# Message passing on 313 edge tiles: one-hots 14 nodes wide, moved on three nodes per tile, in place of 32 nodes wide

### What does this kernel compute?

```python
s_j = silu(x[src][:, 384:] @ W1 + b1) @ W3 + b3
edge_basis = rbf(r) * cutoff(r) @ W2 + b2
s1, s2, s3 = split(s_j * edge_basis)
v_msg = v_j * s1 + s3 * edge_attr
x = x + segment_sum(concat(v_msg, s2), dst)          # first pass over the edges
# per node: U, V, norm, gates (h) from the new x, then
msg = concat(v * s1, dot + s3)[src]
x = x + segment_sum(msg, dst)                        # second pass over the edges
out = layernorm(x0 + x)
```

### Which lines change?

Each tile t of a group gets a window of its own, `WINDOW_NODES` = 14 nodes wide, that starts `WINDOW_STEP` = 3 nodes further on per tile (3 x 0 to 3 x 5; 18 for the seventh tile of the last group). `window_at` holds that start; it is subtracted from the receivers once, so that `rel_c` counts from the window. The receivers' one-hots are written into the window only, at their place in a 32-wide buffer that is cleared once at the start; the matmuls that read them (`add_up`) are 32 wide as before. The keys are 10 x 14 = 140 in place of 320; the count matmul writes 14 columns of each of 10 blocks of a PSUM bank, and `add_counts` adds 29 columns per block (32 for the last group). `base` is one lower than the lowest receiver, and table and sum rows are shifted by `NODE_SHIFT` = 18. The run-time check is made per tile, for both ends of its window. The tile of padding alone (the 314th) is neither gathered nor multiplied nor counted.

```diff
-    EXTRA = -(-N // SPAN)
+    EXTRA = -(-(N + NODE_SHIFT) // WINDOW_NODES)
+    HOT_PITCH = 4 * SPAN + WINDOW_STEP
+    COUNTED = WINDOW_STEP * (GROUP - 1) + WINDOW_NODES
-    KEYS = NW * SPAN
+    KEYS = NW * WINDOW_NODES
...
+        hot_flat = r_rad.cut(2 * WIDE * HOT_PITCH).rearrange("p (b e) -> p b e", b=2)
+        hot = hot_flat[:, :, 0:WIDE * 4 * SPAN].rearrange("p b (t k m) -> p b t k m", t=WIDE, k=4)
+        hot_windows = hot_flat.rearrange("p b (t e) -> p b t e", t=WIDE)[:, :, :, 0:4 * SPAN].rearrange(
+            "p b t (k m) -> p b t k m", k=4)[:, :, :, :, 0:WINDOW_NODES]
...
+        def tiles_in(i):
+            return min(2, NT - 2 * i)
...
-                for j in range(2):
+                for j in range(tiles_in(i)):
                     g.indirect_dma_start(
...
+            for k in range(GROUP):
+                v.memset(window_at[:, k:k + GROUP * (NCOL // GROUP - 1) + 1:GROUP], float(WINDOW_STEP * k)).then_inc(S["window_at_set"], 1)
+            dve.wait_ge(S["window_at_set"], GROUP)
+            v.memset(window_at[:, GROUP * LG:NCOL], float(WINDOW_STEP * GROUP)).then_inc(S["window_at_set"], 1)
+            v.memset(hot_flat, 0.0).then_inc(S["hot_cleared"], 1)
...
-            v.tensor_copy(columns(dst_c[:, :]), turned(0)).then_inc(S["edges_taken"], 1)
+            dve.wait_ge(S["window_at_set"], GROUP + 1)
+            v.tensor_tensor(columns(dst_c[:, :]), turned(0), columns(window_at[:, :]), ALU.subtract).then_inc(S["edges_taken"], 1)
...
-            then(v.tensor_reduce(top_f[:, 0:NG], by_group(bank[1][0:1, 0:NCOL]), AX.X, ALU.max))
...
-            then(v.tensor_tensor(top_f[:, 0:NG], top_f[:, 0:NG], base_f, ALU.subtract))
+            then(v.tensor_tensor(tile_base.rearrange("p (n i) -> p n i", i=GROUP), by_group(window_at[0:1, :]),
+                                 base_f.unsqueeze(2).to_broadcast((1, NG, GROUP)), ALU.add))
+            v.tensor_tensor(top_f[:, 0:NG * GROUP], bank[1][0:1, 0:NG * GROUP], tile_base, ALU.subtract).then_inc(S["dve_step"], 1)
+            steps[0] += 1
+            then(v.scalar_tensor_tensor(out=top_f[:, NG * GROUP:2 * NG * GROUP], in0=tile_base, scalar=float(WINDOW_NODES - 2),
+                                        in1=bank[0][0:1, 0:NG * GROUP], op0=ALU.add, op1=ALU.subtract))
             then(v.tensor_reduce(widest, top_f, AX.X, ALU.max))
...
-                v.tensor_tensor(hot[:, b, 0:T, 1:4, :], hot[:, b, 0:T, 0:1, :].to_broadcast((P, T, 3, SPAN)),
-                                ea_c[:, :, t].rearrange("p k j -> p j k").unsqueeze(3).to_broadcast((P, T, 3, SPAN)),
+                v.tensor_tensor(hot_windows[:, b, 0:T, 1:4, :], hot_windows[:, b, 0:T, 0:1, :].to_broadcast((P, T, 3, WINDOW_NODES)),
+                                ea_c[:, :, t].rearrange("p k j -> p j k").unsqueeze(3).to_broadcast((P, T, 3, WINDOW_NODES)),
                                 ALU.mult).then_inc(L["hot_made"], 1)
...
-                v.tensor_tensor(into, into, bank[6][:, 0:KEYS].rearrange("p (s d) -> p s d", s=NW), ALU.add
+                wide = SPAN if n == LG - 1 else COUNTED
+                into = counts[:, :, bass.ds(at, wide)]
+                v.tensor_tensor(into, into, counted_nodes[:, :, 0:wide], ALU.add
...
-                    last = mm(bank[6][:, 0:KEYS], src_hot[:, n % 2, :, t], key_hot[:, n % 2, t, :],
+                    at = WINDOW_STEP * t
+                    last = mm(counted_nodes[:, :, at:at + WINDOW_NODES], src_hot[:, n % 2, :, t],
+                              key_hot[:, n % 2, t, :].rearrange("p (s d) -> p s d", s=NW),
```

101 lines of the change are left out of this document (56 added, 45 removed).

### What did one profiled run look like?

The page is one execution under the profiler, slowest core; times in us unless marked ns, Lnnn a source line. Parts: engine busy times, 40 slices in busy tenths (PEclk is TensorE's granted clock), DMA queues, the critical chain, the costliest instruction groups (busy, mean ns, idle before and its releaser), DMA issues.

```text
span 519.7 us, 14474 instructions
## 1 busy us (share of the span) xinstructions
PE 455.2 (88%) x5181; PEld 289.5 (56%) x5181; DVE 446.5 (86%) x773; ACT 445.6 (86%) x841; POOL 354.6 (68%) x376
## 2 busy tenths in 40 slices
PE   4948788879998998989979998898998898889995
PEld 3434445446654655655645565465565565568783
DVE  6789899999999999999999999999998988821192
ACT  3549998988999999899999999899999989958452
POOL 8837777777777777777777777777777777830200
PEclk9976999999999999999999999999999999999998
DMA  8797888888888888888888988888888888610022
GB/s 236 263 346 236 264 254 265 268 273 260 269 274 254 272 277 273 261 264 255 251 252 277 283 266 270 257 272 262 256 255 249 289 257 257 211 47 1 3 103 101
DMA packets 46687, 123.18 MB, mean 237 GB/s; under 512 B 9441, under 2 KB 22309, under 8 KB 46605
## 3 DMA queue, kind: packets, MB, share of 16 engines
q0 software_dynamic: 25120, 102.91, 63.9%
q1 hardware_dynamic: 17245, 13.33, 8.3%
q10 hardware_dynamic: 4240, 5.90, 3.4%
HBM read 110.11 MB, written 12.00 MB: 235 GB/s over the span
## 4 chain that ended last, share of the span: by engine, by line
POOL 32%; PE 25%; issue 15%; DVE 12%; DMA 11%; ACT 2%; DVEq 0%; SPq 0%; ACTq 0%; POOLq 0%
POOL side L604 24%; POOL work L604 9%; DMA side<-node_table,src_c 8%; PE psum L1563 7%; DVE side L1133 4%; PE psum L1454 3%; PE psum L1416 3%; DVE side L1130 2%; PE psum L1428 2%; PE psum L1448 2%; PE psum L1349 2%; DMA w<-in_L_gnn_W 1%; PE psum L1474 1%; PE psum L1492 1%; DMA node_table<-work 1%
## 5 line engine op out<-in xcount | busy, mean ns | idle before, releaser
L604 POOL DMA_INDIRECT side<-node_table,src_c x234 | 233.6, 998 | 71.3 <-issue 67.7
L743 ACT ACTIVATE side<-key_no,less_key 128x320 bf16<-128x320 f32 x314 | 160.6, 566 | 0.4
L752 ACT ACTIVATE scratch<-side,one_f 128x640 bf16<-128x640 bf16 x157 | 129.5, 825 | 0.0
L1448 PE MATMUL psum<-side,scratch 128*32 128x512 f32 x468 | 123.1, 605 | 1.2 <-DVE side L1133 1.2
L1133 DVE TENSOR_TENSOR side<-side,psum 128x768 f32<-128x768 f32 x117 | 110.6, 945 | 0.0
L604 POOL DMA_INDIRECT work<-node_table,src_c x80 | 84.6, 1058 | 31.5 <-issue 29.3
L1416 PE MATMUL psum<-w2s,scratch 128*128 128x384 bf16 x314 | 79.1, 335 | 28.2 <-DVE side L1133 22.5
L1454 PE MATMUL psum<-side,scratch 128*32 128x128 f32 x1404 | 98.4, 275 | 0.0
L1130 DVE TENSOR_TENSOR side<-side,psum 128x512 f32<-128x512 f32 x117 | 79.6, 680 | 15.1 <-DMA side<-node_table,src_c 14.8
L1454 PEld LDWEIGHTS psum<-side,scratch 128*32 128x32 f32 x1404 | 71.1, 109 | 0.0
L1428 PE MATMUL psum<-scratch 128*128 128x320 bf16 x314 | 65.4, 318 | 0.0
(11 more groups left out here) (224 smaller groups left out, 781.9 us busy)
## 6 DMA issues: line engine op xcount, KB each, us to landing
side<-node_table,src_c POOLq DMA_INDIRECT x234
sum_rows<-stage SPq DMA_DIRECT2D x208, 16.0 KB
sum_rows<-zeros_bf SPq DMA_DIRECT2D x3, 896.0 KB, 8.2
node_table<-work ACTq DMA_DIRECT2D x8, 320.0 KB, 5.0
scratch<-sum_rows SPq DMA_DIRECT2D x10, 256.0 KB, 4.3
out<-xw SPq DMA_DIRECT2D x9, 256.0 KB
xw<-in_x ACTq DMA_DIRECT2D x2, 768.0 KB, 11.7
work<-node_table,src_c POOLq DMA_INDIRECT x80
```

What stands on the lines that cost most here:

```text
L604: g.indirect_dma_start(out=rows[i % SLOT_PAIRS][:, j, :], out_offset=None, in_=node_table, in_offset=bass.IndirectOffsetOnAxis(ap=src_c[:, ...
L743: a.activation(key_off[:, b, j, :], key_no[:, :], ACT.Abs, bias=less_key[:, t:t + 1]).then_inc(L["key_off_made"], 1)
L752: a.activation(key_hot[:, n % 2, t:t + 2, :], key_off[:, b, :, :], ACT.Relu, bias=one_f[:, :], scale=-1.0).then_inc(L["key_hot_made"], 1)
L1448: mm(bank[b][j * SPAN:(j + 1) * SPAN, :], hot[:, n % 2, t + j, 0, :], rows[s][:, j, 0:4 * C], start=first, stop=True, skip_group_check=True)
```

### How long did it take before?

| what | us |
|---|---|
| median of 3 runs | 520.38 |
| lowest, highest run | 519.41, 523.2 |
| span of the profiled execution | 519.7 |
| GpSimd's gathers in it, first start to last end | 35.65 to 449.25 |
| first matmul of the end (L1563) | 457.49 |
| busy: PE, VectorE, ScalarE, GpSimd | 455.2, 446.5, 445.6, 354.6 |

### Faster or slower?

The kernel now needs 1.1% less time.

The changed kernel took 518.27 us in the median of four runs (513.84 to 524.06) beside 521.52 for the kernel before: a ratio of 0.9886, 95% interval 0.984 to 0.9932. Run again with more runs it took 515.85 beside 523.1, 0.9868 (0.9819 to 0.9917). So it is faster by 1.1 to 1.3%, some 6 to 7 us.

The account below looks back on a forecast made before the run. GpSimd, issuing gathers without a pause, was taken as the bound. One-hots -4.4, tile of padding -2.1 and the rest 0 make -6.5 us: 513.2 for the profiled span of 519.7, 513.9 for the median, range 509 to 518.5.

Parts of the forecast that it names:

- Keys and counts: ScalarE's keys 92 us less, TensorE's counts at most 26 less, all beside the gathers: nothing gained in itself.
- What the one-hots do to the gathers: In the loop, shorter L1107 and L1110 hold gathers for less time: 4.4 us saved, between 1.7 and 6.0.
- what it needs must be free 0.13 us after its start: In the loop, a gather stands still if a two-input VectorE step runs 0.13 us after its start.
- d x d / 2.5: Average cost to gathers, coming every 1.25 us, of a VectorE step of length d: 12.0 us for L1110 before.
- the other 14.6 us, drawn anew, 2 us either way: Gather stretching not from L1107 or L1110: drawn anew as VectorE's steps shift, 2 us allowed either way.
- The tile of padding: At the loop's end, leaving out the last tile starts L1563 2.1 us sooner (1.3 to 2.8).
- one tile saves 0.5: TensorE's last add-up at the loop's end: 1.05 us for two tiles, 0.5 less for one.
- Only the tail moves: Rival: gather meetings no better than random, other stretches draw badly, only some 2 us left: 518.3 us; 17%.
- The busy engines were the bound: Rival: the loop follows VectorE and shortens with its lost work, to 496 us; 6%.
- VectorE falls into step: Rival: VectorE waits for rows, L1119 and L1110 meet gather starts, 11 us more stretch, 529 us; 5%.
- TensorE's clock: Rival on TensorE's clock, at 1.00 before; the 2.4 GHz level was expected to stay; 1%.
- The gathers' sum must drop by 2 to 6 us: Sign: the forecast falls unless gathers' summed time drops 2 to 6 us beyond the one left out.

Follow-up runs that it names:

- runs 3 and 4: Changed kernel with, in 3, the receivers' one-hots 32 wide again: 521.58 us; in 4, keys and counts 32 nodes per block again: 516.49 us.
- experiment 10: Changed kernel with sine pieces cut in two and GpSimd's subtractions held back until VectorE's last node step before the end: 510.94 us, ratio 0.9765.
- experiment 7: Changed kernel with the loop's sine pieces cut in two, VectorE waiting on itself between the halves: 512.2 us, ratio 0.9773.
- runs 5 and 6: Changed kernel with one more VectorE step per group: in 5 with two SBUF inputs, 521.5 us; in 6 with one, 512.58 us.

### Why was the prediction right or wrong?

**What bounds it: right.** In all fourteen profiles no gap between gathers exceeded 0.32 us, and the loop is 390.2 us plus the stretch. The kernel with the keys 32 wide and the one with the one-hots 32 wide confirm it from both sides.

**Keys and counts, costed at nothing: right.** Sizes too: 413 and 521 ns for ScalarE's two key steps (420 and 533 worked out); the counts went by columns, (0.68 - 0.30) / 6 = 0.063 us each, the lower of the two bounds.

**What the one-hots do to the gathers: the hold right, its price off, and the term made of two that I had not separated.** I took 4.4 us, between 1.7 and 6.0. On their own they save 6.4, just over the upper bound. The step at fault is "what it needs must be free 0.13 us after its start" and the d x d / 2.5 that I built on it: a step that begins after the gather doesn't hold it. With d - 0.16 in place of d chance gives an estimate of 8.2 us for the two one-hot steps before and 1.6 after, 6.6 saved, beside the measured 7.4, 1.0 and 6.4. So L1110's 5.5 us stood against 7.5 and not against 12.0, and the lucky order that I wanted to keep was mostly none. What I allowed for "the other 14.6 us, drawn anew, 2 us either way" wasn't neutral: the sine pieces alone rose by 3.7 us on average, with the slacker VectorE. Over the profiles the whole stretch is 23.0 us with wide one-hots (21.2, 25.7, 22.2) and 18.9 with narrow ones (21.1, 16.7, 18.5, 19.5): 4.1 less. That 4.4 came so close is partly luck.

**The tile of padding: right in kind, too large.** 2.1 us forecast (1.3 to 2.8); the profiles show 1.1 and 1.7 for the changed kernel and 1.3 for the tile alone. Pair 156 started 452.09 - 446.34 = 5.75 us after the gather in place of 6.43, so 0.68 sooner where I took 0.9: seven counts saved 0.63 (0.5 taken), and the 0.4 from a VectorE with less behind it didn't come. Its products took 0.88 in place of 1.54, as worked out. The step that failed is "one tile saves 0.5" for the last add-up. It took 453.03 to 454.07 (1.08 us before 455.15), 1.04 us, as long as for two tiles. It stands in the earlier trace rows once one looks: the two tiles' matmuls, x2 in a row of 0.62 us, have 32 columns of weights each and go to different rows of PSUM, and one of them alone also takes 0.62. They had run beside each other all along. And 0.3 us more were lost behind it: TensorE waited 1.08 us for ScalarE there (L777), 0.79 before. 0.68 + 0.66 - 0.29 is the 1.06 measured, but for rounding.

**The start, costed at nothing: right.** The large memset took 1.80 us, from 3.98, and VectorE still had 0.54 of idle time before 6.32. The check made VectorE's tables 0.8 us later relative to the first gather, which no gather waited for.

**The rivals.** "Only the tail moves" (518.3) looked true from the one profile and from its run, but not over the runs. "The busy engines were the bound" (496) is refuted by runs 3 and 4. "VectorE falls into step" named a real loss, at 3.7 us rather than the 11 it needed, but neither its place nor its mechanism: I had tied it to the one-hots and the senders, and it came from the 800-element pieces, which didn't fall into step but lost the favourable places that they have while VectorE is full. TensorE's clock sank somewhat in the profile, by windows:

```profile
75.00:120.00 45.00, 34.70 (x484) 20.74 (x488) 37.95 (x63) 27.93 (x73) 34.92 (x34) 0.96 0.84 263
...
400.00:440.00 40.00, 37.10 (x489) 22.95 (x489) 32.99 (x58) 29.78 (x75) 30.55 (x32) 0.93 0.88 272
```

In the first, where the earlier trace rows had 1.00, it cost nothing, since the gathers didn't wait; near the end of the loop it may cost 1 to 2 us, as in experiment 10.

**Against the signs I had named:** gaps as said, ScalarE idle for 27% of the loop where I had said a fifth, VectorE waiting for rows at 50 pairs, the one-hots' stretch 1.2 and 1.4 us (1 to 4), but the end of the loop only 1.06 and 1.69 us sooner where I had said some 2. "The gathers' sum must drop by 2 to 6 us" failed in the first profile (0.1) and held in the second (4.5): I had given a sign for one profile whose scatter was as large as the effect.

### What carries over to other kernels?

When GpSimd issues gathers back to back, price every VectorE step with two SBUF inputs by the square of its length, less 0.16 us here, and cut the long ones with a wait between the halves: 42 small cuts in the kernel before gained as much as narrowing the one-hots. An engine at 86% busy isn't a bound, and giving it slack isn't free, since slack changes where its steps meet the pacing engine: here it took away a favourable order. If the pace is made of chance meetings, one profile is one draw: separate the stretch by cause in several profiles before believing a sum.

### What the hardware did that I had not expected

- The hold goes both ways, and several instructions of the holder can count as one: a VectorE step of 0.28 us took 5.50 us under four subtractions of GpSimd in a row (4.93 us), while another got in after the first of four (1.38 us). A gather held by VectorE got in after the first half of a cut step each time, 9 times in experiment 7's profile, where VectorE waits on itself before the second.
- Which of the two begins first decides: 740 of 740 steps that began 0.06 us or more before a gather and outlasted its first 0.18 us stretched it, and 1 of 312 that began in its first 0.13 us.
- Useless work on VectorE, 38 us of it, went with over 30 us less waiting for landed rows, 3 to 7 us less stretch of the sine pieces, and a time of 512.6 us beside the changed kernel's 515.9 and 518.3.
- By the Trainium skill (SBUF — State Buffer, "Who interferes with whom") a VectorE instruction with two SBUF inputs contends with a GpSimd instruction that reads SBUF, and one with one input outside the fast modes does not. The pair of runs 5 and 6 agrees: 19 stretched gathers and 5.0 us for 753 ns of two inputs, none for 745 ns of one.
